# Expert biases added by TensorE as three exact bf16 parts, and one rectifier instruction for a tile

### What does this kernel compute?

```python
x = x + gnn(layernorm(x), adj, W, a_1, a_2, a_12, W_1, W_2)     # x: (16, 512, 128)
x = x + ffn(layernorm(x), ...)

def ffn(x, gate_w, gate_b, w1, b1, w2, b2, gamma, beta):        # E=16, K=2, F=256
    gate_logits = x @ gate_w + gate_b
    topk_vals, topk_idx = jax.lax.top_k(gate_logits, K)
    topk_w = jax.nn.softmax(topk_vals, axis=-1)
    h = jax.nn.relu(jnp.einsum('bsh,ehf->bsef', x, w1) + b1)
    expert_out = jnp.einsum('bsef,efh->bseh', h, w2) + b2
    sel = jnp.take_along_axis(expert_out, topk_idx[:, :, :, None], axis=2)
    y = x + jnp.sum(topk_w[..., None] * sel, axis=2)
    mu, var = jnp.mean(y, axis=-1, keepdims=True), jnp.var(y, axis=-1, keepdims=True)
    return (y - mu) / jnp.sqrt(var + EPS) * gamma + beta
```

### What was edited?

Each bias value is cut by VectorE into three bf16 numbers whose sum is the float32 value (`bias_cut`, once, in turn 9 of the graph stretch). They go through DRAM into `bias_sum`, in partitions 0, 32 and 64 of 96, where the other partitions are cleared by GpSimd in turn 1. In the expert stretch TensorE starts each accumulation with a bf16 matmul of these 96 partitions with ones: one for each half of the hidden layer and one for the output. ScalarE's rectifier then needs no bias and covers 256 columns in one instruction; VectorE's add of the second bias is gone. ScalarE and VectorE no longer read the expert numbers of the tiles, and TensorE fetches them in its first product. The final work of a graph is placed four tiles later (its store five), the loads of the old bias forms are gone, and so is the transpose of `b1`.

```diff
--- before.py
+++ after.py
@@ -49,9 +49,12 @@
     AB = 2
     VB = 4
     RB = 4
+    PARTS = 3
 
     bins = nc.dram_tensor("expert_bins", (PAD_ROW + P, ROW), F32, kind="Internal").ap()
     results = nc.dram_tensor("expert_results", (TOK * K, D), F32, kind="Internal").ap()
+
+    bias_parts = nc.dram_tensor("bias_parts", (PARTS, E, F + D), BF16, kind="Internal").ap()
 
     with ExitStack() as ctx:
         def sb(name, shape, dt=F32):
@@ -88,9 +91,9 @@
         gate_sb = sb("gate_sb", [P, E])
         gate_bias = sb("gate_bias", [P, E])
         w2_sb = sb("w2_sb", [P, E * FC * D])
-        b1_rows = sb("b1_rows", [E * FC, P])
-        b1_cols = sb("b1_cols", [P, E * FC])
-        b2_all = sb("b2_all", [P, E * D])
+        bias_rows = sb("bias_rows", [E, F + D])
+        bias_part = sb("bias_part", [E, PARTS, F + D], BF16)
+        bias_sum = sb("bias_sum", [PARTS * 32, E * (F + D)], BF16)
         gamma_all = sb("gamma_all", [P, D])
         beta_all = sb("beta_all", [P, D])
 
@@ -108,6 +111,7 @@
             no_edge = graph_only.enter_context(nc.sbuf_tensor("no_edge", [P, TPG, N], BF16))
             relu4 = graph_only.enter_context(nc.sbuf_tensor("relu4", [P, 2, N], F32))
             prob = graph_only.enter_context(nc.sbuf_tensor("prob", [P, TPG, N], F32))
+            bias_rest = graph_only.enter_context(nc.sbuf_tensor("bias_rest", [E, 2, F + D], F32))
         yy = sb("yy", [P, YB, TPG, K * D])
         acc = sb("acc", [P, AB, TPG * D])
         feat = sb("feat", [P, TPG, D])
@@ -172,7 +176,6 @@
         s_early, s_gnn_w, s_late, s_const = sem("early_made"), sem("gnn_weights_loaded"), sem("late_loaded"), sem("constants_made")
         s_first_w, s_gate_w = sem("first_weights_loaded"), sem("gate_weights_loaded")
         s_M, s_u1, s_W21 = sem("query_weights_made"), sem("query_bias_steps"), sem("product_weights_centred")
-        s_b1, s_b1_cols = sem("b1_transposed"), sem("b1_cols_copied")
         s_wt, s_wt_sb = sem("setup_matmul_done"), sem("setup_copied")
         s_x, s_adj = [sem(f"x_loaded_{u}") for u in range(3)], sem("adj_loaded")
         s_mask = sem("mask_made")
@@ -203,13 +206,15 @@
         s_w1 = [sem(f"expert_w1_loaded_{u}") for u in range(WS)]
         s_mm2, s_y = sem("expert_out_done"), sem("expert_out_made")
         s_sc = [sem(f"results_scattered_{u}") for u in range(XS)]
-        s_gap, s_gtanh, s_biased = sem("gap_made"), sem("gate_tanh_made"), sem("bias_added")
+        s_gap, s_gtanh = sem("gap_made"), sem("gate_tanh_made")
         s_yy = [sem(f"results_loaded_{u}") for u in range(YB)]
         s_fvar = sem("final_var_made")
         s_sum, s_fs, s_beta = sem("tokens_summed"), sem("final_stats"), sem("beta_added")
         s_centred, s_fmv, s_frs, s_fo = sem("final_centred"), sem("final_mean_var"), sem("final_rstd"), sem("final_made")
         s_root, s_newton = sem("final_root_made"), sem("final_rstd_steps")
         s_out = sem("out_stored")
+        s_biases, s_cut, s_parts = sem("biases_loaded"), sem("bias_cut_steps"), sem("bias_parts_stored")
+        s_cleared, s_bias_sum = sem("bias_sum_cleared"), sem("bias_parts_loaded")
         s_landed, s_yy_end = sem("graph_results_landed"), [sem(f"end_results_loaded_{u}") for u in range(2)]
         s_yy_late, s_half_out = sem("late_results_loaded"), sem("last_half_made")
 
@@ -306,8 +311,8 @@
 
         LAG = 3
 
-        LOAD_AT, STATS_AT, CENTRE_AT, ROOT_AT, FINAL_AT = 38, 37, 38, 43, 42
-        FETCH_AT, STORE_AT = 33, 50
+        LOAD_AT, STATS_AT, CENTRE_AT, ROOT_AT, FINAL_AT = 38, 41, 42, 47, 46
+        FETCH_AT, STORE_AT = 37, 55
         LOADED, STORED = (NT - 1 - LOAD_AT) // 8 + 1, (NT + LAG - 1 - STORE_AT) // 8 + 1
 
         def graph_at(t, first):
@@ -339,7 +344,9 @@
             for r in regs:
                 eng.free_register(r)
 
-        LATE = 5
+        LATE = 3
+        SPLIT_AT = 9
+        CUTS = 5
         GATE_STEPS, SLOT_STEPS = 3, 2
 
         def bin_wait(eng, g):
@@ -380,14 +387,23 @@
                 if g + 2 < G:
                     load_x(g + 2)
                 if g == 2:
-                    sp.dma_start(b1_rows[:, :], b1.rearrange("e (c p) -> (e c) p", p=P)).then_inc(s_late, 16)
                     sp.dma_start(gamma_all[:, :], bcast(gamma, D)).then_inc(s_late, 16)
                     sp.dma_start(beta_all[:, :], bcast(beta, D)).then_inc(s_late, 16)
                 if g == 3:
                     sp.dma_start(w2_sb[:, :].rearrange("p (a d) -> p a d", d=D),
                                  w2.rearrange("e (c p) d -> p (e c) d", p=P)).then_inc(s_late, 16)
                 if g == 4:
-                    sp.dma_start(b2_all[:, :], bcast(b2.rearrange("e d -> (e d)"), E * D)).then_inc(s_late, 16)
+                    sp.dma_start(bias_rows[:, F:], b2).then_inc(s_biases, 16)
+                    sp.dma_start(bias_rows[:, 0:F], b1).then_inc(s_biases, 16)
+                if g == SPLIT_AT + 2:
+                    sp.wait_ge(s_cut, CUTS)
+                    sp.dma_start(bias_parts.rearrange("j e d -> e j d"), bias_part[:, :, :]).then_inc(s_parts, 16)
+                if g == SPLIT_AT + 3:
+                    sp.wait_ge(s_parts, 16)
+                    sp.wait_ge(s_cleared, 1)
+                    for j in range(PARTS):
+                        sp.dma_start(bias_sum[32 * j:32 * j + 1, :],
+                                     bias_parts[j:j + 1].rearrange("j e d -> j (e d)")).then_inc(s_bias_sum, 16)
 
             sp.wait_ge(s_const, 1)
             sp.dma_start(bins[PAD_ROW:PAD_ROW + P, :], pad_rows[:, :]).then_inc(s_padrow, 16)
@@ -506,6 +522,8 @@
                     pool.wait_ge(s_exp, k * TPG + n)
 
             def body(k, b, h):
+                if k == 1:
+                    nc.gpsimd.memset(bias_sum[:, :], 0.0).then_inc(s_cleared, 1)
                 if has(k, 4):
                     pool.wait_ge(s_slot, k - 3)
                     pool.wait_ge(s_row_out, k - 3)
@@ -679,7 +697,6 @@
             free_registers(act, regs)
             act.wait_ge(s_tab_done, 1)
             act.wait_ge(s_late, 16 * LATE)
-            act.wait_ge(s_b1_cols, 1)
             experts = TileNumbers(act, expert_i, E - 1)
             for t in range(WF):
                 load_expert(act, experts.of(t), t)
@@ -690,13 +707,9 @@
                 nc.scalar.copy(xgT[:, t % NB, :], xT_of(t)).then_inc(s_xgt, 1)
 
             def hidden_relu(t):
-                e = experts.of(t)
                 act.wait_ge(s_mm1, t + 1)
                 wait_for(act, s_mm2, t - NB + 1)
-                for c in range(FC):
-                    r = nc.scalar.activation(hidT[:, t % NB, c * P:(c + 1) * P], hidden_of(t, c), ACT.Relu,
-                                             bias=b1_cols[:, bass.ds(e * FC + c, 1)])
-                r.then_inc(s_hr, 1)
+                nc.scalar.activation(hidT[:, t % NB, :], bank[t % NB][:, P:P + F], ACT.Relu).then_inc(s_hr, 1)
 
             def final_root_of(g):
                 act.wait_ge(s_fvar, g + 1)
@@ -715,7 +728,6 @@
             for step in range(NT + LAG):
                 if step >= LAG:
                     hidden_relu(step - LAG)
-                    experts.ahead(step - LAG)
                 if step < NT:
                     x_copy(step)
                 if graph_at(step, FETCH_AT) is not None and graph_at(step, FETCH_AT) < LOADED:
@@ -864,7 +876,6 @@
 
 
             pe.wait_ge(s_late, 16 * LATE)
-            nc.tensor.transpose(bank[1][:, 0:E * FC], b1_rows[:, :], ident[0:E * FC, 0:E * FC]).then_inc(s_b1, 1)
             pe.wait_ge(s_diag, 1)
             for j in range(2):
                 last = mm(bank[0][:, j * XT:(j + 1) * XT], ones[0:XP, :], diag[0:XP, j, :], start=True, stop=True)
@@ -872,7 +883,7 @@
 
 
             pe.wait_ge(s_tab_done, 1)
-            pe.wait_ge(s_b1_cols, 1)
+            pe.wait_ge(s_bias_sum, 16 * PARTS)
 
             experts = TileNumbers(pe, expert_i, E - 1)
 
@@ -885,24 +896,28 @@
             def first(t):
                 pe.wait_ge(s_xgt, t + 1)
                 pe.wait_ge(s_w1[t % WS], 16 * (t // WS + 1))
+                e = experts.of(t)
                 for c in range(FC):
-                    m1 = mm(hidden_of(t, c), w1_cur[:, t % WS, c * P:(c + 1) * P], xgT[:, t % NB, :], start=True, stop=True)
+                    mm(hidden_of(t, c), bias_sum[:, bass.ds(e * (F + D) + c * P, P)], ones_bf[0:PARTS * 32, :],
+                       start=True, stop=False)
+                    m1 = mm(hidden_of(t, c), w1_cur[:, t % WS, c * P:(c + 1) * P], xgT[:, t % NB, :], start=False, stop=True)
                 m1.then_inc(s_mm1, 1)
 
             def second(t):
                 e = experts.of(t)
                 pe.wait_ge(s_hr, t + 1)
+                mm(out_psum(t), ones_bf[0:PARTS * 32, :], bias_sum[:, bass.ds(e * (F + D) + F, D)], start=True, stop=False)
                 for c in range(FC):
                     m2 = mm(out_psum(t), hidT[:, t % NB, c * P:(c + 1) * P],
```

(33 more changed lines are left out.)

### Where does the old version spend its time?

One profiled execution on the slowest core, in us unless ns is written; L12 is line 12 of the kernel. 1 busy time (PEld: TensorE's weight loads), 2 busy tenths in 40 slices (PEclk: granted clock), 3 DMA queues, 4 the chain that ended last, 5 costly groups with the idle time before them and its releaser, 6 DMA issues.

```text
span 531.3 us, 12033 instructions
## 1 busy us (share of the span) xinstructions
PE 413.5 (78%) x2908; PEld 344.7 (65%) x2908; DVE 381.8 (72%) x1622; ACT 322.2 (61%) x932; POOL 325.7 (61%) x354
## 2 busy tenths in 40 slices
PE   4799999999999999999621199697797878886640
PEld 3357777777777777777521089587686768776640
DVE  4235788788788887877757835357968768788787
ACT  2578889888888898887320057455446545544530
POOL 2111247777778777766777437776757775767770
PEclk9989999999999999999955589999979989999985
DMA  5236733333444333231115657678797888878843
GB/s 159 99 112 201 235 116 110 90 102 136 134 141 135 134 116 86 80 121 36 43 50 105 154 134 212 193 211 261 219 294 222 234 258 234 251 224 234 240 126 99
DMA packets 88867, 84.23 MB, mean 159 GB/s; under 512 B 11160, under 2 KB 75328, under 8 KB 88672
## 3 DMA queue, kind: packets, MB, share of 16 engines
q1 hardware_dynamic: 63520, 54.21, 35.3%
q0 software_dynamic: 8672, 16.93, 9.1%
q10 hardware_dynamic: 16608, 12.33, 8.5%
HBM read 61.19 MB, written 23.22 MB: 159 GB/s over the span
## 4 chain that ended last, share of the span: by engine, by line
PE 31%; DVE 20%; ACT 12%; SPq 12%; issue 11%; DMA 6%; POOL 6%; ACTq 1%; DVEq 1%; POOLq 0%
PE bank L766 6%; SPq L425 5%; SPq L351 5%; PE bank L796 5%; POOL expert_bins L497 5%; PE bank L756 4%; PE bank L774 4%; DVE no_edge L921 3%; ACT relu L575 3%; DVE bank L1188 3%; DMA xg<-expert_bins 3%; DMA expert_results<-y,xg 3%; PE bank L813 2%; PE bank L765 2%; PE bank L896 2%
## 5 line engine op out<-in xcount | busy, mean ns | idle before, releaser
L538 POOL DMA_INDIRECT expert_results<-y,xg x143 | 144.8, 1012 | 72.5 <-DVE y L1191 39.7
L497 POOL DMA_INDIRECT expert_bins<-row_out,slots x128 | 136.2, 1064 | 40.0 <-issue 32.7
L697 ACT ACTIVATE hidT<-bank,b_cols 128x128 f32<-128x128 f32 x286 | 90.7, 371 | 63.9 <-PE bank L889 31.0
L896 PE MATMUL bank<-w_sb,hidT 128*128 x572 | 93.8, 288 | 10.4 <-ACT hidT L697 10.4
L889 PE MATMUL bank<-xgT,w_cur 128*128 128x128 f32 x572 | 91.8, 285 | 9.8 <-ACT xgT L690 8.0
L889 PEld LDWEIGHTS bank<-xgT,w_cur 128*128 128x128 f32 x572 | 79.2, 201 | 11.3 <-ACT xgT L690 9.1
L896 PEld LDWEIGHTS bank<-w_sb,hidT 128*128 128x128 f32 x572 | 77.8, 197 | 13.2 <-issue 12.5
L943 DVE CUSTOM_DVE_ANT_0 prob<-bank,relu 128x512 f32<-128x512 f32 x64 | 43.6, 682 | 45.9 <-ACT relu L575 45.8
L1188 DVE TENSOR_TENSOR bank<-bank,b_all 128x128 f32<-128x128 f32 x143 | 42.0, 294 | 43.0 <-PE bank L896 37.4
L774 PEld LDWEIGHTS bank<-vh,probT 128*128 128x128 f32 x512 | 63.2, 192 | 14.5 <-issue 13.9
L766 PE MATMUL bank<-featT,qT 128*128 128x512 f32 x128 | 67.2, 607 | 0.0
(11 more groups left out here) (146 smaller groups left out, 692.8 us busy)
## 6 DMA issues: line engine op xcount, KB each, us to landing
w_cur<-in_L_ffn_w_dram SPq DMA_DIRECT2D x135, 128.0 KB
adj_sb<-in_adj_dram SPq DMA_DIRECT2D x16, 1024.0 KB
xg<-expert_bins SPq DMA_DIRECT2D x143, 65.0 KB
yy<-expert_results ACTq DMA_DIRECT2D x14, 512.0 KB, 5.3
x_sb<-in_x_dram SPq DMA_DIRECT2D x16, 256.0 KB
out_dram<-x_sb ACTq DMA_DIRECT2D x12, 256.0 KB
expert_results<-y,xg POOLq DMA_INDIRECT x143
expert_bins<-row_out,slots POOLq DMA_INDIRECT x128
```

The source lines that it names most:

```text
L497: nc.gpsimd.indirect_dma_start(bins, bass.IndirectOffsetOnAxis(ap=slots[:, r, i, j:j + 1], axis=0), row_out[:, r, j, i, :], None).then_inc ...
L538: nc.gpsimd.indirect_dma_start(results[0:not_finished(t), :], bass.IndirectOffsetOnAxis(ap=xg[:, t % XS, D:D + 1].bitcast(U32), axis=0), y ...
L697: r = nc.scalar.activation(hidT[:, t % NB, c * P:(c + 1) * P], hidden_of(t, c), ACT.Relu, bias=b1_cols[:, bass.ds(e * FC + c, 1)])
L896: m2 = mm(out_psum(t), hidT[:, t % NB, c * P:(c + 1) * P], w2_sb[:, bass.ds((e * FC + c) * D, D)], start=(c == 0), stop=(c == FC - 1))
```

### How long did it take before?

| what | value |
|---|---|
| time, median of 3 (lowest, highest) | 531.68 us (531.24, 532.33) |
| the profiled execution: time, span | 533.06 us, 531.3 us |
| busy in the span: PE, DVE, ACT, POOL | 413.5, 381.8, 322.2, 325.7 us |
| 360 to 400 us: PE, DVE, ACT, POOL busy; granted clock; DMA | 32.02, 30.71, 21.62, 26.23 us; 0.91; 0.86 |
| 400 to 440 us | 31.77, 30.32, 20.56, 27.96 us; 0.91; 0.85 |
| 440 to 480 us | 32.65, 34.14, 21.84, 27.22 us; 1.00; 0.80 |
| 500 to 531 us | 9.42, 26.54, 6.98, 12.43 us; 0.74; 0.42 |
| rectifier of the graph stretch (128x512, ACT L575), mean | 587 ns |

### Did it help?

Slower: a run takes 0.70% more time than it did.

| | before | after |
|---|---|---|
| time, median of 12 (lowest, highest) | 531.52 us (528.76, 532.78) | 535.24 us (532.67, 537.06) |
| ratio to before | | 1.0070, 95% interval 1.0049 to 1.0092 |
| the profiled execution: time, span | 533.06, 531.3 us | 534.43, 532.4 us |

The changed kernel is 0.7% slower.

The account below looks back on a forecast made before the run. It took VectorE as fullest and in the buffer-freeing ring, with GpSimd and DMA leaving little. Gains of 7, 3 and 2 us (register stalls) against costs of 1.5 and 3 us gave 7.5 us less: 524 us, 80% range 515 to 533.

Parts of the forecast that it names:

- priced the matmuls at 0.17 to 0.33 us a tile: Expert stretch, TensorE: three added bf16 matmuls cost 0.17 us a tile, 0.33 if weight loads aren't hidden; 24 to 47 us.
- most of it in waits that exist now: Expert stretch: most of the added 24 to 47 us of TensorE time falls into waits already there.
- VectorE for the fullest engine: Expert stretch, 440 to 480 us: VectorE busy 34.1 of 40 us, TensorE 32.7; each tile passes VectorE.
- 7 us of a shorter stretch for VectorE's add: Expert stretch: of 42 us of VectorE work removed, bias add and wait between steps, 7 us shorten the stretch.
- ScalarE's saving: Expert stretch: two activations of 0.372 us become one of about 0.44 us, saving 0.3 us a tile.
- the right rival, TensorE as the bound: Expert stretch: TensorE gains up to 0.33 us a tile and becomes the bound; about 536 us; slower given 0.18.
- the low clock phases: Expert stretch, within the rival: TensorE, at 1.17 us a tile plus up to 0.33, becomes the bound at lower clock.
- cutting and clearing together: Graph stretch: cutting the biases and the memset together add 1.5 us.
- moving the final work four tiles back: End of the kernel: one graph's statistics move behind the last tile, adding 3 us.
- the 3 us that the prediction took off there for the adds: After 500 us, VectorE busy 26.5 of 31 us: 13 tiles' adds fall out, 3 us less.

### Why was the prediction wrong?

It forecast 7.5 us less, and the kernel became 3.7 us slower (531.52 to 535.24 us, ratio 1.0070).

**The main cause: TensorE became the slowest engine of the expert stretch.** A tile takes 1.00 us of TensorE between equal steps before and 1.34 after, as each of three bf16 matmuls with its weight load costs 0.11 us. GpSimd's scatters started no closer than 1.28 us in any trace, 1.29 as a rule. The removed work on VectorE and ScalarE could therefore bring a tile down to 1.34 us at best and not to 1.29. What then still holds TensorE comes on top: from 330 to 490 us five waits where it reads the expert numbers, once in 16 tiles, take 3.5 us. Without the three matmuls, and so without both biases in its output, the kernel took 524.62 us (ratio to before 0.9886, where the change has 1.0070), some 10 us less. With only the output bias on TensorE, 1.11 us a tile, it took 526.91 us (0.9894). The hidden bias on TensorE, two of the three matmuls, is thus the part that makes the change a loss.

**The second cause: a late start.** The expert stretch itself got 5.4 us shorter (204.5 to 199.1 us in the profiled executions), but its first product came 6.9 us later. 3.8 us of that arise early in the graph stretch, where GpSimd's clearing of the bias array holds up VectorE. With the clearing moved into a pause of VectorE the kernel was 3.1 us faster. The forecast missed by 11.2 us; the two causes were not removed together, so it is not shown that 10 and 3.1 us add up.

**The step that failed.** The prediction priced the matmuls at 0.17 to 0.33 us a tile, and the measured 0.34 is just above its upper end; it then booked "most of it in waits that exist now". Those waits are not free room: at 1.34 us for 1.29 TensorE itself sets the pace. Next to an average tile of 1.45 us (110 tiles in 160 us) its 1.17 us of busy time looked like room for them. The prediction also took VectorE for the fullest engine, which by its own table held only from 440 to 480 us; from 360 to 440 us TensorE was busier, 63.8 us of 80 for 61.0. The test that was missing is to add up each engine's own time per tile and ask which is largest afterwards: 1.00 + 0.34 for TensorE against 1.29 for GpSimd. The Trainium skill, "Perfetto Trace Analysis", Identifying the Most-Contended Engine, warns that matmul busy time is no good measure of distance to the limit, as matmuls are pipelined. The trace agrees that it misleads, though here the records look too long and not too short: those of one tile before, the first product, the second and the transpose, are 0.61, 0.61 and 0.27 us long, 1.49 together, and repeat every 1.00 us.

**Where the prediction was right, and where by luck.** It counted 7 us of a shorter stretch for VectorE's add. With the add gone and the hidden bias left on ScalarE the kernel is 1.1% faster than before, and first product to last second product is 191.9 us for 204.5, although this kernel still has the late start. But the final work is placed four tiles later in it too, and ScalarE's waits for the signal that a graph's results have landed are gone with that (26.0 us from 315 to 515 us before, none after, 13.7 us again with the old placement in the changed kernel). How much is the add's and how much the placing's was not separated. ScalarE's saving wasn't needed for it: its two activations are in that faster kernel. The prediction also named the right rival, TensorE as the bound, with 536 us against 535.24 measured. That its number is so near is in part luck. It thought of the low clock phases, whereas the granted clock was 1.00 all through 360 to 480 us (before, 0.91 from 360 to 440 us), and it left the stretch as long as it was and put the loss on the final work, whereas the stretch got shorter and the loss lay at its start.

**The setup was mis-sized.** The prediction gave 1.5 us to cutting and clearing together. The cut cost 0.5 us (masks of graphs 9 and 10). The clearing by GpSimd, 5.21 us long from 26.77 us, ran beside VectorE's edge mask, the conversion of a graph's adjacency that TensorE needs for its next matmul; the mask then took 3.85 us instead of 1.23. TensorE waited 2.86 us for it and then ran 4 us at 0.60 of its clock, and the next mask started 3.8 us later after this one than before. With the clearing moved into a pause of VectorE the kernel took 532.29 us (ratio to before 1.0012 instead of 1.0070), 3.1 us less. The Trainium skill, "SBUF — State Buffer", Who interferes with whom, says that `tensor_scalar` in a two-port mode and a GpSimd instruction share one pair of ports and that the one issued first keeps the other out wholly. The trace agrees: the mask, 1.22 us long when alone, started after the clearing had begun and ended 1.09 us after its end, at 33.07 us for 31.98; with the clearing moved to 7.42 us it ended at 12.63 and the mask that it met at 13.72, again 1.09 us later.

**The work behind the last tile.** The prediction charged 3 us for moving the final work four tiles back. With the old places the changed kernel took 535.22 us, the same as with the new ones. The time behind the last product did shrink, from 19.9 to 17.7 us, but the stretch in front grew by 3.5 us in that profile, so the tail alone was not a price. Nor did the 3 us that the prediction took off there for the adds show: that time was 20.4 us before and 19.9 after.

**What isn't settled.** The late fetch of TensorE's expert numbers puts 1.5 us between first transpose and first product; fetched early, the gap closes in the trace, but the medians (532.06 against 532.29 us, intervals of 0.0052 and 0.0044 of ratio) don't show whether it reaches the end. Why the bins' last scatter landed 1.1 us slower in the changed kernel (4.40 us against 3.31) was not tried; in the six traces of its variants it took 3.43 to 3.90 us.

### What carries over to other kernels?

Before work is moved to an engine "with idle time", take each engine's time per tile from the distance of equal steps where it runs freely, add the move, and look which is largest; average busy shares hide that TensorE at 1.34 us passes GpSimd at 1.29. Measure the halves of a change apart: without the hidden bias on TensorE this one was a gain of 1.1%, as a whole a loss of 0.7%. A one-off memset on GpSimd can stop a VectorE instruction for the rest of the memset's length, 2.6 us here: look at what VectorE does in those microseconds.

### What did the runs show of the hardware?

A bf16 matmul of 96x128 by 128 columns between float32 ones costs TensorE 0.11 us with its weights, at full clock, twice the 0.055 us that the slope between 512 and 16 columns suggested for the columns alone. A float32 product of 128x128 by 128 columns shows as two records and costs 0.22 us, a transpose of the same size as one and 0.11. A memset of 96x6144 bf16 on GpSimd took 5.21 us in all seven traces that have it, and a VectorE mask that met it ended 1.08 to 1.09 us after it in all five traces where they met. Scatters of 128 rows of 512 bytes from GpSimd start 1.28 to 1.29 us apart at best, 0.98 us of them busy.
